# Half-height matmuls, two side by side, for the low pass of the rotary attention scores

## The chip, the cores and the metric

The kernel runs on one NeuronCore of a Trainium2 chip. The metric is the device time of one launch in microseconds (us). Engines are TensorE (PE in the profile; its weight loads are PEld), VectorE (DVE), ScalarE (ACT), GpSimd (POOL) and SyncE (SP), each with its own queue of instructions, ordered among each other by semaphores.

## What is computed

A decoder block on x of 4 x 512 x 512: multi-head attention with a low-rank latent (16 heads), a quantised feed-forward part, and a mixture of 8 experts. Each part ends in a layer norm. The change touches the attention scores alone:

```python
query = jnp.concatenate([q_nope, q_pe], -1)            # 128 + 64 per head, q_pe rotated
key_s = jnp.concatenate([k_nope, broadcast(k_pe)], -1)  # k_pe rotated, shared by all heads
scores = jnp.einsum('bhqd,bhkd->bhqk', query, key_s) * SCALE
scores = jnp.where(causal, scores, -inf)
probs = softmax(scores)
attn = jnp.einsum('bhqk,bhkd->bhqd', probs, v)
```

## The kernel before, in words

Float32 products are made from parts: every operand x is split into x_hi (rounded to the format of a fast matmul, F32R) and x_lo = x - x_hi, and a product is hi*hi + hi*lo + lo*hi (split_matmul, lines L88, L89 and L90). k_nope is folded into the query's weights, so a head's scores are a product of q (128 rows) with the latent key (key_hi, key_lo) plus a rotary product of 64 rows.

For the rotary product qr_stacked holds, for head h of a pair, 128 rows: for h = 0 the rounded query in rows 0 to 63 and its rest in rows 64 to 127; for h = 1 the halves change places. kr_hi and kr_lo hold the same 64 rows of the rotated key twice, in both halves. One matmul with kr_hi thus gives (q_hi + q_lo) * kr_hi (L567), and one with kr_lo gives (q_hi + q_lo) * kr_lo (L568).

The attention phase has 8 pairs of heads (p), and in each 8 turns s: batch s // 2, head h = s % 2. In a turn TensorE computes the scores (function scores) of four query tiles q of 128 rows; tile q sees (q + 1) * 128 keys, so its matmuls have 128, 256, 384 or 512 columns. Tile 3 lies in score bank 0, tiles 2 and 0 in bank 1, tile 1 in bank 2, and the order is 3, 2, 0, 1. For h = 0 a bf16 matmul of an identity with the mask (L570) adds the causal mask; for h = 1 VectorE adds it (L767). The semaphore score_mm counts three times per turn: after tile 3, after tiles 2 and 0, and after tile 1.

VectorE takes the row maxima (L772) as score_mm counts, ScalarE the exponentials (L684) as the maxima come, and VectorE later normalises. Meanwhile TensorE handles the turn before: it transposes the probabilities (L585) into prob_bank and score bank 2, ScalarE rounds them (pt_hi, L692), VectorE takes the rest (pt_lo, L788), and TensorE multiplies them by the values into mixed_bank (function mix, which waits for turn_lo, the count of pt_lo steps). In ScalarE's queue pt_hi of the turn before stands behind the four exponentials of this turn. Between the transposes and mix stands one front product (the next query, or in odd turns a rotary one and the output projection).

The rotated query is made once per batch and pair: TensorE (L88 to L90 into front_bank), VectorE (L754, L755), GpSimd (L865, L867), then ScalarE copies the rounded halves (L675, L676), and GpSimd subtracts them (L869, L870), which counts rope_ready; the next even turn's scores wait for that. The order is written out by hand in function pair of each engine.

Of the kernel before, what the change touches and what calls it, by code (L numbers as in the profile page):

```python
# [18 lines left out]
F32R = mybir.dt.float32r  # L19
# [3 lines left out]
ACT = mybir.ActivationFunctionType  # L23
AX_X = mybir.AxisListType.X

P = 128
B, S, D = 4, 512, 512
# [17 lines left out]
SEEN = [(q + 1) * P for q in range(QB)]  # L45


def past(engine, semaphore, count):

    if not (isinstance(count, int) and count == 0):  # L50
        engine.wait_ge(semaphore, count)
# [34 lines left out]
def split_matmul(nc, out, w_hi, w_lo, x_hi, x_lo, start, stop):  # L86

    nc.tensor.matmul(out, w_hi, x_hi, start=start, stop=False)  # L88
    nc.tensor.matmul(out, w_hi, x_lo, start=False, stop=False)  # L89
    return nc.tensor.matmul(out, w_lo, x_hi, start=False, stop=stop)  # L90
# [280 lines left out]
def attention_phase(nc, g, io):  # L371
# [4 lines left out]
    with ExitStack() as stack:  # L376
        m = Space(nc, stack)
# [9 lines left out]
        q_hi = m.sb("q_hi", [P, S], F32R)  # L387
        q_lo = m.sb("q_lo", [P, S], F32R)
        rot = m.sb("qrot", [P, S])
        rot_swapped = m.sb("qrot_swapped", [P, S])  # L390


        qr = m.sb("qr_stacked", [P, 2, S], F32R)
        probs = m.sb("probs", [P, 2, sum(SEEN)])
        neg_max = m.sb("neg_max", [P, 2, QB])
        row_sum = m.sb("row_sum", [P, 2, QB])
# [12 lines left out]
        GROUPS = ((3,), (2, 0), (1,))  # L409
# [3 lines left out]
        def score_at(q):  # L413

            bank, at = {3: (0, 0), 2: (1, 0), 0: (1, 3 * P), 1: (2, 0)}[q]
            return score[bank][:, at:at + SEEN[q]]

        def probs_at(h, q, start, size):

            at = sum(SEEN[:q]) + start  # L420
            return probs[:, h, at:at + size]

        def pt_at(x, k):

            at = sum(S - i * P for i in range(k))
            return x[:, at:at + S - k * P]

        def turned_at(k):

            bank, at = {0: (turned[0], 0), 1: (turned[1], 0), 3: (turned[1], 3 * P), 2: (score[2], 2 * P)}[k]  # L430
            return bank[:, at:at + S - k * P]
# [15 lines left out]
        score_mm = m.sem("score_mm")  # L447
# [20 lines left out]
        def front_uses(s, last):  # L468

            uses = [("rope", s // 2 + 1)] if s % 2 and not (last and s == NS - 1) else []  # L470
            if not (last and s == NS - 1):
                uses.append(("query", s + 1))
            if s in (1, 2):
                uses.append(("outw", s - 1))
            if s in (6, 7) and not last:
                uses.append(("wq", s - 6))
            return uses

        def front_index(s, last):

            return 4 + sum(len(front_uses(i, False)) for i in range(s))
# [5 lines left out]
        @block.sync  # L487
        def _(sp):
            wv_n = io["w_kv"][:, NOPE:, :].rearrange("h d c -> d h c")
            wo_n = io["w_o_t"].rearrange("(h p) n -> p h n", p=P)  # L490

            def load_outputs(p):
                sp.dma_start(raw_v[:], wv_n[:, bass.ts(p, 2), :]).then_inc(outw_in, 16)
                sp.dma_start(raw_o[:], wo_n[:, bass.ts(p, 2), :]).then_inc(outw_in, 16)

            load_outputs(0)
            with sp.Fori(1, NP) as p:
                sp.wait_ge(wq_ready, 2 * p)
                sp.wait_ge(wr_ready, p)
                load_queries(sp, g, io, p)  # L500
                sp.wait_ge(wo_ready, 2 * p)
                load_outputs(p)


        def over_pairs(engine, pair):
            pair(0, True, False)
            with engine.Fori(1, NP - 1) as p:
                pair(p, False, False)
            pair(NP - 1, False, True)

        @block.tensor
        def _(pe):
# [43 lines left out]
            def scores(p, s):  # L556
                b, h = s // 2, s % 2
                pe.wait_ge(q_ready, NS * p + s + 1)
                pe.wait_ge(rope_ready, B * p + b + 1)
                past(pe, exp_done, NG * (NS * p + s))  # L560
                for q in [q for group in GROUPS for q in group]:
                    n, tile = SEEN[q], slice(q * P, (q + 1) * P)
                    out = score_at(q)
                    keys = slice(b * S, b * S + n)
                    split_matmul(nc, out, q_hi[:, tile], q_lo[:, tile], g.key_hi[:, keys], g.key_lo[:, keys],
                                 True, False)
                    nc.tensor.matmul(out, qr[:, h, tile], g.kr_hi[:, keys], start=False, stop=False)  # L567
                    last = nc.tensor.matmul(out, qr[:, h, tile], g.kr_lo[:, keys], start=False, stop=h == 1)  # L568
                    if h == 0:
                        last = nc.tensor.matmul(out[:, q * P:n], g.ident_b[:], g.mask[:], start=False, stop=True)  # L570
                    if q != 2:
                        last.then_inc(score_mm, 1)

            def turn(j, s, parts, scored=0):

# [42 lines left out]
            def pair(p, first, last):  # L618
                for s in range(NS):
# [3 lines left out]
                    if s == 0:  # L623
                        before[0] = (p, "wq", 1)
                    scores(p, s)
                    if s % 2 == 0:
                        if back:
# [36 lines left out]
        @block.scalar  # L664
        def _(act):
            def front_one(kind, p, a, index, front=front):
                if kind == "outw":
                    act.wait_ge(front_mm, index + 1)
                    nc.scalar.activation(wo_hi[:, a, :], front[:], ACT.Copy).then_inc(outw_hi, 1)
                elif kind == "query":  # L670
                    act.wait_ge(front_mm, index + 1)
                    nc.scalar.activation(q_hi[:], front[:], ACT.Copy).then_inc(q_hi_ready, 1)
                elif kind == "rope":
                    act.wait_ge(rope_turned, B * p + a + 1)
                    nc.scalar.activation(qr[0:64, 0, :], rot[0:64, :], ACT.Copy)  # L675
                    nc.scalar.activation(qr[64:P, 1, :], rot[64:P, :], ACT.Copy).then_inc(rope_hi, 1)  # L676

            def softmax(j, h, first_two):
                if not first_two:
                    act.wait_ge(turn_mm, 3 * (j - 1))  # L680
                for i, group in enumerate(GROUPS):
                    act.wait_ge(max_ready, NG * j + i + 1)
                    for q in group:
                        last = nc.scalar.activation(probs_at(h, q, 0, SEEN[q]), score_at(q), ACT.Exp,  # L684
                                                    bias=neg_max[:, h, q:q + 1], accum_out=row_sum[:, h, q:q + 1])
                    last.then_inc(exp_done, 1)

            def turn(j, parts):
                for i in parts:
                    act.wait_ge(turn_mm, 3 * j + i + 1)  # L690
                    for k in ((0,), (1, 3), (2,))[i]:
                        last = nc.scalar.activation(pt_at(pt_hi, k), turned_at(k), ACT.Copy)  # L692
                    last.then_inc(turn_hi, 1)

            def mix(j, h):
                act.wait_ge(mix_mm, j + 1)
                nc.scalar.activation(mix_hi[:, h, :], mixed[:], ACT.Copy).then_inc(mix_hi_ready, 1)

            def pair(p, first, last):
                for s in range(NS):  # L700
                    j = NS * p + s
                    back = not (first and s == 0)
                    uses = front_uses(s, last)
                    index = FRONT * p + front_index(s, last)
                    softmax(j, s % 2, first and s < 2)
                    if back:
                        turn(j - 1, (0, 1, 2))
                    for i, (kind, a) in enumerate(uses):
                        if kind in ("rope", "query"):
                            front_one(kind, p, a, index + i)  # L710
                    if back:
                        mix(j - 1, (s - 1) % 2)
                    for i, (kind, a) in enumerate(uses):
                        if kind == "outw":
                            front_one(kind, p, a, index + i)

            for i, kind, a, bank in READ_PROLOGUE:
                front_one(kind, 0, a, i, bank)
            over_pairs(act, pair)
            turn(NS * NP - 1, (0, 1, 2))  # L720
            mix(NS * NP - 1, 1)
# [1305 lines left out]
```

## Time and profile before

| | |
|---|---|
| median of three runs | 2160.98 us (2160.35 to 2163.02) |
| profiled execution, its own time | 2163.83 us |
| its span in the profile | 2162.0 us |
| TensorE busy | 2024.0 us, 94% of the span |
| VectorE, ScalarE, GpSimd busy | 56%, 35%, 22% |
| 250 to 500 us (attention): TensorE, VectorE, ScalarE busy | 249.56, 187.62, 109.09 us |
| granted TensorE clock there | 1.00 |

The first 100 us or so are the latent phase, from there to about 912 us runs attention, to about 1120 us the quantised part, and then the experts. Matmul records overlap: the end of each is modelled, so the cost of one in a dense row is read from its start to the next one's start.

### The profile page before, as it was taken

The page shows a single profiled execution, that of the slowest core. Times are in us where ns is not written, and L with a number is a line of the kernel's source. Part 1 is how long each engine was busy: PE and PEld are TensorE (multiplying, and loading weights), DVE is VectorE, ACT ScalarE, POOL GpSimd, SP SyncE. Part 2 cuts the span into 40 slices and gives each one's busy share as a digit, 9 for nine tenths or more (in the row PEclk, how much of TensorE's full clock was granted, in tenths as well). Part 3 has the DMA queues.
Part 4 walks back from the last instruction along what each step waited for, and adds up shares of the span by engine and source line. Part 5 has one row for each costly group of instructions (what it writes and reads, how often), then busy time and mean ns, then how long its engine had stood idle before and what let it go on. Part 6 is the DMA issues. An engine that isn't in the chain of part 4 may idle for free.

```text
span 2162.0 us, 27582 instructions
## 1 busy us (share of the span) xinstructions
PE 2024.0 (94%) x9913; PEld 1673.0 (77%) x9920; DVE 1212.8 (56%) x2650; ACT 750.2 (35%) x1645; POOL 479.2 (22%) x436
## 2 busy tenths in 40 slices
PE   7699999999999999935699999999999999999997
PEld 6578888888888888833478787788877888888886
DVE  5567777777777777788553345534355322222224
ACT  5344444444444444434323232312332222212221
POOL 1211122211111222011221233123311333113330
PEclk9899999999999999967799999999999999999999
DMA  5100000000000000030202212021202111011101
GB/s 188 44 13 14 13 14 12 13 12 13 12 13 12 25 0 1 1 117 0 88 1 78 78 69 67 12 69 59 69 0 98 59 59 48 10 58 58 58 0 39
DMA packets 63938, 86.30 MB, mean 40 GB/s; under 512 B 16128, under 2 KB 28288, under 8 KB 63872
## 3 DMA queue, kind: packets, MB, share of 16 engines
q1 hardware_dynamic: 50560, 82.27, 11.1%
q10 hardware_dynamic: 13312, 3.15, 0.9%
q8 instruction: 41, 0.67, 0.1%
q14 instruction: 25, 0.20, 0.0%
HBM read 78.07 MB, written 4.19 MB: 38 GB/s over the span
## 4 chain that ended last, share of the span: by engine, by line
PE 46%; DVE 4%; ACT 1%; issue 0%; ACTq 0%; DMA 0%; SPq 0%; DVEq 0%
PE ring_bank L88 15%; PE ring_bank L90 15%; PE ring_bank L89 15%; DVE late_amax L1663 1%; PE side_bank L1465 1%; DVE ring_bank L1837 0%; PE side_bank L1415 0%; DVE h_lo L1839 0%; ACT h_hi L1637 0%; DVE xt_lo L1759 0%; DVE res L917 0%; DVE res L1694 0%; ACTq L1589 0%; DVE res L1847 0%; DVE norm_out_stats L1851 0%
## 5 line engine op out<-in xcount | busy, mean ns | idle before, releaser
L1837 DVE TENSOR_TENSOR ring_bank<-ring_bank,silu 128x512 f32<-128x512 f32 x128 | 89.3, 698 | 370.9 <-ACT silu L1635 370.8
L1635 ACT ACTIVATE silu<-ring_bank 128x512 f32<-128x512 f32 x128 | 76.5, 598 | 523.0 <-PE ring_bank L90 500.4
L1895 POOL TENSOR_TENSOR lo_gate<-raw_gate,hi_gate 128x512 fp32r<-128x512 f32 x64 | 83.1, 1299 | 747.5 <-ACT hi_gate L1550 741.9
L88 PE MATMUL ring_bank<-hi_down,h_hi 128*128 128x512 f32 x512 | 200.6, 392 | 4.6 <-DVE h_lo L1839 4.6
L88 PE MATMUL ring_bank<-xt_hi,hi_gate 128*128 128x512 f32 x512 | 204.5, 399 | 0.0
L1847 DVE SCALAR_TENSOR_TENSOR res<-ring_bank,weight,res 128x512 f32<-128x512 f32 x128 | 91.5, 748 | 196.9 <-PE ring_bank L90 196.9
L90 PE MATMUL ring_bank<-xt_hi,lo_gate 128*128 128x512 f32 x512 | 200.3, 391 | 0.0
L89 PE MATMUL ring_bank<-xt_lo,hi_gate 128*128 128x512 f32 x512 | 200.3, 391 | 0.0
L89 PE MATMUL ring_bank<-lo_down,h_hi 128*128 128x512 f32 x512 | 199.9, 390 | 0.0
L90 PE MATMUL ring_bank<-hi_down,h_lo 128*128 128x512 f32 x512 | 199.7, 390 | 0.0
L90 PE MATMUL ring_bank<-xt_hi,lo_up 128*128 128x512 f32 x512 | 199.3, 389 | 0.0
L88 PE MATMUL ring_bank<-xt_hi,hi_up 128*128 128x512 f32 x512 | 199.2, 389 | 0.0
L89 PE MATMUL ring_bank<-xt_lo,hi_up 128*128 128x512 f32 x512 | 199.2, 389 | 0.0
L684 ACT ACTIVATE probs<-score_bank,neg_max 128x512 f32<-128x512 f32 (+3 forms) x256 | 132.5, 525 | 176.1 <-DVE neg_max L772 176.1
L865 POOL TENSOR_TENSOR qrot_swapped<-qrot_swapped,sin 128x512 f32<-128x512 f32 x32 | 41.4, 1294 | 589.4 <-DVE qrot_swapped L755 589.4
L1839 DVE TENSOR_TENSOR h_lo<-ring_bank,h_hi 128x512 fp32r<-128x512 f32 x128 | 88.6, 692 | 85.2 <-ACT h_hi L1637 85.2
L772 DVE TENSOR_REDUCE neg_max<-score_bank 128x1 f32<-128x512 f32 (+3 forms) x256 | 116.9, 487 | 24.4 <-PE score_bank L570 21.1
L1637 ACT ACTIVATE h_hi<-ring_bank 128x512 fp32r<-128x512 f32 x128 | 76.7, 599 | 139.8 <-DVE ring_bank L1837 139.8
L88 PEld LDWEIGHTS ring_bank<-hi_down,h_hi 128*128 128x128 f32 x512 | 96.5, 188 | 27.1 <-DVE h_lo L1839 6.0
L788 DVE TENSOR_TENSOR pt_lo<-prob_bank,pt_hi 128x512 fp32r<-128x512 f32 (+2 forms) x192 | 86.1, 504 | 53.1 <-ACT pt_hi L692 53.1
L90 PEld LDWEIGHTS ring_bank<-xt_hi,lo_gate 128*128 128x128 f32 x512 | 96.6, 189 | 20.7
L88 PEld LDWEIGHTS ring_bank<-xt_hi,hi_gate 128*128 128x128 f32 x512 | 96.8, 189 | 20.2
(334 smaller groups left out, 4855.9 us busy)
## 6 DMA issues: line engine op xcount, KB each, us to landing
raw_gate<-in_w_g SPq DMA_DIRECT2D x16, 1024.0 KB, 5.3
raw_up<-in_w_u SPq DMA_DIRECT2D x16, 1024.0 KB, 7.5
raw_down<-in_w_d SPq DMA_DIRECT2D x16, 1024.0 KB, 5.2
res<-in_x SPq DMA_DIRECT2D x4, 1024.0 KB, 7.8
raw_o<-in_w_o_t SPq DMA_DIRECT2D x8, 512.0 KB, 3.7
out_y<-res SPq DMA_DIRECT2D x8, 512.0 KB, 5.2
x_t<-in_x_t SPq DMA_DIRECT2D x3, 1024.0 KB, 5.6
raw_q<-in_wq_nope SPq DMA_DIRECT2D x8, 384.0 KB, 3.2
```

Of the source, the lines that this page charges most:

```text
L88: nc.tensor.matmul(out, w_hi, x_hi, start=start, stop=False)
L89: nc.tensor.matmul(out, w_hi, x_lo, start=False, stop=False)
L90: return nc.tensor.matmul(out, w_lo, x_hi, start=False, stop=stop)
L684: last = nc.scalar.activation(probs_at(h, q, 0, SEEN[q]), score_at(q), ACT.Exp, bias=neg_max[:, h, q:q + 1], accum_out=row_sum[:, h, q:q + 1])
L772: last = nc.vector.tensor_reduce(neg_max[:, h, q:q + 1], score_at(q), AX_X, ALU.max, negate=True)
L788: last = nc.vector.tensor_tensor(pt_at(pt_lo, k), turned_at(k), pt_at(pt_hi, k).bitcast(F32), ALU.subtract)
L1635: nc.scalar.activation(silu[:], gate[f][:], ACT.Silu).then_inc(silu_ready, 1)
L1637: nc.scalar.activation(h_hi[:, f, :], up[f][:], ACT.Copy).then_inc(h_hi_ready, 1)
L1837: nc.vector.tensor_tensor(up[f][:], up[f][:], silu[:], ALU.mult).then_inc(h_ready, 1)
L1839: nc.vector.tensor_tensor(h_lo[:, f, :], up[f][:], h_hi[:, f, :].bitcast(F32), ALU.subtract).then_inc(h_split, 1)
L1847: nc.vector.scalar_tensor_tensor(row, down[t][:], weight[:, u * QB + t, bass.ds(e, 1)], row, ALU.mult, ALU.add).then_inc(down_added, 1)
L1895: nc.gpsimd.tensor_tensor(w_lo[which][:, at, part], raw[which][:, at, part], w_hi[which][:, at, part].bitcast(F32), ALU.subtract).then_inc ...
```

## The change

The product with kr_lo keeps only the rounded query, 64 rows instead of 128. For two query tiles at a time, (3, 2) and then (0, 1), the first four products of both tiles are issued, then their two kr_lo products of 64 rows each: one in the half of the rows in which qr_stacked has the rounded query, the other in the other half, for which a second copy of the rounded query, q_again, is kept in shifted rows. The term q_lo * kr_lo is dropped, so a part of the computation far below the others in size is left out. The masks of a pair follow both kr_lo products, and score_mm is counted by the same tiles (3, 0 and 1) at their new places. ScalarE makes q_again with two more copies per rotated query.

```diff
         qr = m.sb("qr_stacked", [P, 2, S], F32R)
+        q_again = m.sb("qr_again", [P, S], F32R)
...
-                for q in [q for group in GROUPS for q in group]:
-                    n, tile = SEEN[q], slice(q * P, (q + 1) * P)
-                    out = score_at(q)
-                    keys = slice(b * S, b * S + n)
-                    split_matmul(nc, out, q_hi[:, tile], q_lo[:, tile], g.key_hi[:, keys], g.key_lo[:, keys],
-                                 True, False)
-                    nc.tensor.matmul(out, qr[:, h, tile], g.kr_hi[:, keys], start=False, stop=False)
-                    last = nc.tensor.matmul(out, qr[:, h, tile], g.kr_lo[:, keys], start=False, stop=h == 1)
+                own, shifted = (slice(0, 64), slice(64, P)) if h == 0 else (slice(64, P), slice(0, 64))
+                for pair in ((3, 2), (0, 1)):
+                    for q in pair:
+                        n, tile = SEEN[q], slice(q * P, (q + 1) * P)
+                        keys = slice(b * S, b * S + n)
+                        split_matmul(nc, score_at(q), q_hi[:, tile], q_lo[:, tile], g.key_hi[:, keys],
+                                     g.key_lo[:, keys], True, False)
+                        nc.tensor.matmul(score_at(q), qr[:, h, tile], g.kr_hi[:, keys], start=False, stop=False)
+                    for q in pair:
+                        rows = own if q % 2 else shifted
+                        rotated = qr[own, h, :] if q % 2 else q_again[shifted, :]
+                        tile = slice(q * P, (q + 1) * P)
+                        last = nc.tensor.matmul(score_at(q), rotated[:, tile], g.kr_lo[rows, b * S:b * S + SEEN[q]],
+                                                start=False, stop=h == 1)
+                        if h == 1 and q != 2:
+                            last.then_inc(score_mm, 1)
                     if h == 0:
-                        last = nc.tensor.matmul(out[:, q * P:n], g.ident_b[:], g.mask[:], start=False, stop=True)
-                    if q != 2:
-                        last.then_inc(score_mm, 1)
+                        for q in pair:
+                            last = nc.tensor.matmul(score_at(q)[:, q * P:SEEN[q]], g.ident_b[:], g.mask[:], start=False,
+                                                    stop=True)
+                            if q != 2:
+                                last.then_inc(score_mm, 1)
...
                     act.wait_ge(rope_turned, B * p + a + 1)
+                    nc.scalar.activation(q_again[64:P, :], rot[0:64, :], ACT.Copy)
+                    nc.scalar.activation(q_again[0:64, :], rot[64:P, :], ACT.Copy)
                     nc.scalar.activation(qr[0:64, 0, :], rot[0:64, :], ACT.Copy)
                     nc.scalar.activation(qr[64:P, 1, :], rot[64:P, :], ACT.Copy).then_inc(rope_hi, 1)
```

TensorE's queue in the scores of an even turn, before: tiles 3 (bank 0), 2 and 0 (bank 1), each with its five products and its mask. The names are the bank written, then the moving and the stationary operand.

```order
L567 MATMUL score_bank0<-kr_hi,qr_stacked 128x512
L568 MATMUL score_bank0<-kr_lo,qr_stacked 128x512
L570 MATMUL score_bank0<-mask,ident_b 128x128
L88 MATMUL score_bank1<-key_hi,q_hi 128x384
L89 MATMUL score_bank1<-key_lo,q_hi 128x384
L90 MATMUL score_bank1<-key_hi,q_lo 128x384
L567 MATMUL score_bank1<-kr_hi,qr_stacked 128x384
L568 MATMUL score_bank1<-kr_lo,qr_stacked 128x384
L570 MATMUL score_bank1<-mask,ident_b 128x128
L88 MATMUL score_bank1<-key_hi,q_hi 128x128
```

And the same place after the change. The shapes are those of the output.

```order
L569 MATMUL score_bank0<-kr_hi,qr_stacked 128x512
L88 MATMUL score_bank1<-key_hi,q_hi 128x384
L89 MATMUL score_bank1<-key_lo,q_hi 128x384
L90 MATMUL score_bank1<-key_hi,q_lo 128x384
L569 MATMUL score_bank1<-kr_hi,qr_stacked 128x384
L574 MATMUL score_bank0<-kr_lo,qr_stacked 128x512
L574 MATMUL score_bank1<-kr_lo,qr_again 128x384
L580 MATMUL score_bank0<-mask,ident_b 128x128
L580 MATMUL score_bank1<-mask,ident_b 128x128
L88 MATMUL score_bank1<-key_hi,q_hi 128x128
```

The kr_lo product and the mask of tile 3 have moved behind the four full products of tile 2, and the two kr_lo products and the two masks stand side by side. Tiles 0 and 1 follow in the same manner.

ScalarE's queue in an odd turn, before: behind the last pt_hi come the copies of the rotated query, then the next query and the mix.

```order
L692 ACTIVATE pt_hi<-score_bank2 128x256 [waits pturn_mm]
L675 ACTIVATE qr_stacked<-qrot 64x512 [waits rope_turned]
L676 ACTIVATE qr_stacked<-qrot 64x512
L672 ACTIVATE q_hi<-front_bank 128x512 [waits front_mm]
L697 ACTIVATE mix_hi<-mixed_bank 128x512 [waits mix_mm]
```

And after:

```order
L705 ACTIVATE pt_hi<-score_bank2 128x256 [waits pturn_mm]
L686 ACTIVATE qr_again<-qrot 64x512 [waits rope_turned]
L687 ACTIVATE qr_again<-qrot 64x512
L688 ACTIVATE qr_stacked<-qrot 64x512
L689 ACTIVATE qr_stacked<-qrot 64x512
L683 ACTIVATE q_hi<-front_bank 128x512 [waits front_mm]
L710 ACTIVATE mix_hi<-mixed_bank 128x512 [waits mix_mm]
```

Two copies stand ahead of those whose completion GpSimd's subtractions wait for.

## Rows read from the trace of the kernel before

**Rows 1.** The page: span, busy time by engine, granted clock.
```profile
span 2162.0 us, 27582 instructions
...
PE 2024.0 (94%) x9913; PEld 1673.0 (77%) x9920; DVE 1212.8 (56%) x2650; ACT 750.2 (35%) x1645; POOL 479.2 (22%) x436
...
PEclk9899999999999999967799999999999999999999
```
**Rows 2.** Stretch in attention: busy us (x instructions) by engine, PEclk, DMA share, GB/s.
```profile
250.00:500.00 250.00, 249.56 (x1409) 213.15 (x1408) 187.62 (x447) 109.09 (x301) 48.69 (x38) 1.00 0.04 11
```
**Rows 3.** Timeline, even turn, TensorE: start, length in us, engine, line, out<-in.
```profile
434.14 0.39 PE L568 MATMUL score_bank<-kr_lo,qr_stacked 128*128 128x512 f32 x1
434.37 0.23 PE L570 MATMUL score_bank<-mask,ident_b 128*128 128x128 bf16 x1
...
435.19 0.34 PE L568 MATMUL score_bank<-kr_lo,qr_stacked 128*128 128x384 f32 x1
435.37 0.23 PE L570 MATMUL score_bank<-mask,ident_b 128*128 128x128 bf16 x1
...
435.55 0.27 PE L89 MATMUL score_bank<-key_lo,q_hi 128*128 128x128 f32 x1
...
435.89 0.27 PE L568 MATMUL score_bank<-kr_lo,qr_stacked 128*128 128x128 f32 x1
436.00 0.23 PE L570 MATMUL score_bank<-mask,ident_b 128*128 128x128 bf16 x1
...
436.60 0.28 PE L568 MATMUL score_bank<-kr_lo,qr_stacked 128*128 128x256 f32 x1
436.73 0.23 PE L570 MATMUL score_bank<-mask,ident_b 128*128 128x128 bf16 x1
...
439.89 0.48 PE L88 MATMUL mixed_bank<-pt_hi,val_hi 128*128 128x512 f32 x1
```
**Rows 4.** Timeline, the same turn, VectorE and ScalarE; in brackets the idle time before.
```profile
436.27 1.15 DVE L772 TENSOR_REDUCE neg_max<-score_bank 128x1 f32<-128x384 f32 x3 [0.94 <-PE score_bank L570]
...
437.06 0.58 ACT L684 ACTIVATE probs<-score_bank,neg_max 128x384 f32<-128x384 f32 x1 [0.92 <-DVE neg_max L772]
...
438.42 1.15 ACT L692 ACTIVATE pt_hi<-prob_bank 128x512 fp32r<-128x512 f32 x3
...
439.06 1.35 DVE L788 TENSOR_TENSOR pt_lo<-prob_bank,pt_hi 128x512 fp32r<-128x512 f32 x3 [1.64 <-ACT pt_hi L692]
```
**Rows 5.** Waits of the weight queue, 130 to 910 us: total, times, longest.
```profile
PEld mixed_bank L88 <- DVE pt_lo L788: 2.3, 6, 0.4
```
**Rows 6.** Groups by form, 150 to 1000 us: busy, mean ns of one | idle before.
```profile
L568 PE MATMUL score_bank<-kr_lo,qr_stacked 128*128 128x512 f32 x60 | 23.6, 393 | 0.0
```
**Rows 7.** Timeline, odd turn: TensorE without a mask, and ScalarE's pt_hi.
```profile
520.35 0.34 PE L568 MATMUL score_bank<-kr_lo,qr_stacked 128*128 128x384 f32 x1
...
520.59 0.28 PE L89 MATMUL score_bank<-key_lo,q_hi 128*128 128x128 f32 x1
...
524.40 1.15 ACT L692 ACTIVATE pt_hi<-prob_bank 128x512 fp32r<-128x512 f32 x3 [0.43 <-PE prob_bank L585]
```
**Rows 8.** Timeline: the rotated query's copies and subtractions, and scores that need them.
```profile
528.82 0.63 ACT L676 ACTIVATE qr_stacked<-qrot 64x512 fp32r<-64x512 f32 x1
...
530.87 1.29 POOL L870 TENSOR_TENSOR qr_stacked<-qrot,qr_stacked 64x512 fp32r<-64x512 f32 x1
...
103.63 0.76 PE L88 MATMUL score_bank<-key_hi,q_hi 128*128 128x512 f32 x1 [6.11 <-POOL qr_stacked L870]
...
534.90 0.79 PE L88 MATMUL score_bank<-key_hi,q_hi 128*128 128x512 f32 x1
```
**Rows 9.** Timeline, the turn s = 6: maxima on VectorE, mix on TensorE.
```profile
486.32 1.68 DVE L772 TENSOR_REDUCE neg_max<-score_bank 128x1 f32<-128x512 f32 x4
...
490.46 0.49 PE L88 MATMUL mixed_bank<-pt_hi,val_hi 128*128 128x512 f32 x1 [0.15 <-DVE pt_lo L788]
```

## The prediction

> **What bounds the kernel now.** I read the page first: TensorE is busy for 94% of the span and its clock is granted in full through the attention phase [rows 1]. The table by stretches then shows where the change acts: from 250 to 500 us TensorE is busy for 249.56 of 250 us, while VectorE has 187.62, ScalarE 109.09 and GpSimd 48.69 [rows 2]. The attention phase, some 800 us long, is bound by the rate at which matmuls leave TensorE's queue. It consists of 64 turns (8 head pairs, 4 batches, 2 heads), and each turn computes one set of scores. I call a turn even when h is 0 (the mask is added by TensorE) and odd when h is 1. One even turn is shown [rows 3 to 5]. The reader is to look at distances from start to start, since matmul records overlap: a record of 512 columns lasts 393 ns on average [rows 6], but its successor starts 0.23 us later [rows 3].
>
> **What the change removes: columns streamed.** Of the five products of each query tile the last one (kr_lo) is touched. Its start-to-start distances are 0.23 us (512 columns), 0.18 (384), 0.11 (128) and 0.13 (256) [rows 3], together 0.65 per turn. Afterwards the 384 run beside the 512, and the 128 beside the 256. If a pair costs what its longer member costs, 0.18 + 0.11 = 0.29 us per turn goes, 64 x 0.29 = 18.6 us; if the halves don't run side by side, 0. I take 0.15 for the first pair and 0.03 for the second: a 128-column matmul takes 0.11 us and a 256-column one 0.13, so their distance is not set by columns but by something per instruction (each loads its own weights), and that the new pair still pays twice. 64 x 0.18 = -11.5 us.
>
> The Trainium skill, "TensorE: Matmul & The Clock Gate", Part 3 (Measured speedup), has matmuls in distinct row groups start some 4 ns apart. By that the full 0.29 would go. No row of this trace has two half-height matmuls to compare with.
>
> **Masks, moved.** In even turns the mask matmuls now stand two in a row. One mask costs 0.36 us (start of the 384-column kr_lo to the start of L89 of the next tile) less 0.24 (the same without mask) [rows 3, 7] = 0.12. The second of two finds its neighbour of the same kind; I take off half of its price, twice per even turn, 0.1 x 32 = -3.2 us, between 0 and twice that.
>
> **What it adds on TensorE: switches of form.** Each turn now goes from full-height to half-height matmuls and back twice: 4 switches, 256 in all. The trace has no half-height matmul anywhere, so the price is bounded by neighbours. Below, 0: rows in which only operands and columns change follow one another without a gap. Somewhat above it is the excursion to the bf16 mask and back: 0.12 us for 128 columns, where 512 columns take 0.23, so 128 columns' worth would be 0.06; the other 0.06 is two changes of kind, 0.03 each. From above: a record lasts 0.39 and its successor starts after 0.23 [rows 3, 6], so 0.16 us of a matmul is still under way when the next one starts. If the array has to be empty before its form changes, that 0.16 is laid bare; if the next weights also can't be loaded ahead, the 0.11 of a 128-column matmul comes on top, 0.27. I take 0.10, midway between the excursion's 0.03 and the 0.16, because a half-height exit has less left to empty: 256 x 0.10 = +25.6 us, with ends 0 and 69.
>
> The Trainium skill, "TensorEngine Tiling (Array Packing)", Key Properties, states that a change of tiling mode, unlike a change of tile, drains TensorE. It speaks against this change, which changes mode 4 times a turn for two short pairs; by it the price is not 0, and without it the sum below would come to -1.9 us. This trace neither shows nor excludes it.
>
> **A wait it adds.** VectorE's maxima wait for score_mm. The second count used to come with query tile 0's mask at 436.00, 0.73 us ahead of the last mask at 436.73 [rows 3]. Now tile 0 is finished just ahead of tile 1, so the count comes about 0.05 before the last mask: 0.68 us later against the rest of TensorE's order. The first count (tile 3) is some 0.9 us later too, but VectorE is done with that tile before the second count comes. From the second count hangs a chain without gaps: three maxima (436.27), exponentials (437.06), then, in ScalarE's queue behind them, pt_hi of the turned probabilities (438.42), then pt_lo on VectorE, whose first (0.69 us of the group at 439.06) ends at 439.75 [rows 4]. TensorE's L88 into mixed_bank, which needs it, starts at 439.89 [rows 3]. Slack 0.14 us; on some turns the weight queue already waits there, 2.3 us in 6 waits [rows 5]. So 0.68 - 0.14 = 0.54, say 0.5 us of new idle on TensorE in such turns, and nothing behind it recovers that, since TensorE is the bound. Even turn s = 6 is spared: VectorE comes late from a weight split, starts its maxima at 486.32 and is itself what TensorE waits for [rows 9]. That leaves 3 even turns of 4, less the very first, which has no turn behind it: 23 x 0.5 = +11.5 us. Odd turns have room: ScalarE there waits 0.43 us for the transposes before pt_hi [rows 7], about what the later count moves it, since VectorE comes late to its first mask anyway.
>
> **ScalarE's two copies.** Per rotated query q_again takes two more copies of 64x512, 0.63 us each like L676 [rows 8], 32 x 1.26 = 40 us of ScalarE, which has over half of its time free. They stand ahead of the copies that release GpSimd's L869 and L870. L870 ends at 530.87 + 1.29 = 532.16 and the scores that need it start at 534.90 [rows 8]: slack 2.7 us, 1.4 left. Behind them in ScalarE's queue stand q_hi and mix_hi; their inputs come later. So this is hidden, 31 times. Without that cover it would cost up to 39 us. Once it is not: the very first scores wait 6.11 us for L870 [rows 8], +1.3 us.
>
> **Sum.** -11.5 - 3.2 + 25.6 + 11.5 + 1.3 = +23.7 us. The profiled execution took 2163.8 us (span 2162.0 [rows 1]), so it would become 2187.5. It lies 2.9 above the median of the three runs, 2160.98; against that, 2184.7. I forecast 2185.
>
> **Rivals.**
> (a) The array doesn't empty, the halves run side by side, the wait is as above: -1.9 us, 2159, spread 2152 to 2166. For it: no existing change of kind costs more than 0.03 us. Against it: none of them changes the height.
> (b) As (a), and the wait does not bite either, because the second count is not delayed as I think or ScalarE's order absorbs it: -1.9 - 11.5 = -13.4, 2148. With the full streaming gain 2140. This one ends on the faster side; it decides from a delay of the second count under 0.14 us. Against it are the six waits that exist already.
> (c) Emptying plus weights that can't be loaded ahead, 0.27 a switch: 69.1 - 1.9 = +67, 2228; from 0.21 a switch it is beyond 2212.
> (d) The change doesn't do what it says: the halves run one after the other and no switch costs anything: -3.2 + 11.5 + 1.3 = +9.6, 2171. For it: they follow each other in one queue and end in different banks. Here the wait alone makes it slower.
>
> **How the numbers follow.** The forecast (emptying at 0.04 to 0.16 a switch, 2169 to 2200) gets 0.42, (a) 0.22, (b) 0.10, (c) 0.11, (d) 0.15. A measurement of this kernel can tell some 0.2%, 4.3 us, from no change. Faster than 2156.7: all of (b) and 0.10 of (a), 0.20. Within: 0.12 of (a) and 0.02 of (d), 0.14. Slower: 0.42 + 0.11 + 0.13 = 0.66. The range from 2152 to 2212 leaves out (b) and nearly all of (c), 0.2 together.
>
> **What would show it.** Switches: in the profile after, the start of the first kr_lo of a pair against the kr_hi ahead of it (0.18 us for 384 columns if nothing empties, 0.28 by the forecast), and the start of what follows the pair. Side by side: the second kr_lo starting well under 0.1 us after the first, and the whole pair over in 0.25 us. The wait: idle time of TensorE at L88 into mixed_bank, released by pt_lo, some 0.5 us in 23 turns; if it is missing, that step is wrong. ScalarE: no wait of the scores for GpSimd's last step except the first. All of the difference should lie before 912 us; the phases behind are unchanged. The forecast is wrong altogether if starts across a switch keep the distances of today.

## The result: 2224.1 us, 62 us slower

| | before | after |
|---|---|---|
| median | 2162.0 us (4 runs, 2160.35 to 2165.99) | 2224.12 us (4 runs, 2221.43 to 2225.32) |
| ratio | | 1.0283, 95% interval 1.0265 to 1.0301 |
| profiled execution (its span) | 2163.83 us (2162.0) | 2225.32 us (2223.4) |

The sign was forecast, the size was not: 23.7 us were worked out, 62 came, and the range ended at 2212. The last turn of attention starts at 900.86 us before and at 963.85 after. That is 63.0 us later, where the spans differ by 61.4, so the loss lies in attention, as was said, and the phases behind it are no longer than before.

The page of the kernel after, beside [rows 1], and the stretch of [rows 2]. TensorE now has idle time in attention: 243.24 us busy of 250, where 249.56 were.

```profile
span 2223.4 us, 27646 instructions
...
PE 2061.9 (93%) x9913; PEld 1667.1 (75%) x9920; DVE 1243.2 (56%) x2650; ACT 793.7 (36%) x1709; POOL 483.7 (22%) x436
...
PEclk9799999999999999997699999999999999999999
```
```profile
250.00:500.00 250.00, 243.24 (x1306) 195.38 (x1305) 184.28 (x411) 115.22 (x301) 47.75 (x36) 1.00 0.04 14
```

An odd turn of the kernel after on TensorE (timeline; start, length, line; L574 is the half-height product, marked 64*128). It has no masks on TensorE, so the switch can be read alone.

```profile
445.95 0.34 PE L569 MATMUL score_bank<-kr_hi,qr_stacked 128*128 128x384 f32 x1
446.22 0.49 PE L574 MATMUL score_bank<-kr_lo,qr_stacked 64*128 64x512 f32 x1
446.23 0.43 PE L574 MATMUL score_bank<-kr_lo,qr_again 64*128 64x384 f32 x1
446.64 0.33 PE L88 MATMUL score_bank<-key_hi,q_hi 128*128 128x128 f32 x1
446.81 0.27 PE L89 MATMUL score_bank<-key_lo,q_hi 128*128 128x128 f32 x1
...
447.55 0.28 PE L569 MATMUL score_bank<-kr_hi,qr_stacked 128*128 128x256 f32 x1
447.76 0.33 PE L574 MATMUL score_bank<-kr_lo,qr_again 64*128 64x128 f32 x1
447.76 0.38 PE L574 MATMUL score_bank<-kr_lo,qr_stacked 64*128 64x256 f32 x1
448.08 0.50 PE L88 MATMUL front_bank<-qn_hi,wr_hi 128*128 128x512 f32 x1
```

The two of a pair start at most 0.01 us apart, so they seem to run side by side; the same-half experiment below confirms it. But the way in takes 0.27 us instead of 0.18, and from the pair to the next full-height start it is 0.42, where 512 columns alone take 0.23. The next distance, 0.17, was 0.06 before, in the odd turn of [rows 7]:

```profile
520.53 0.22 PE L88 MATMUL score_bank<-key_hi,q_hi 128*128 128x128 f32 x1
```

The even turn that follows, TensorE, then VectorE and ScalarE of the same turn, beside [rows 3, 4]:

```profile
465.83 0.38 PE L574 MATMUL score_bank<-kr_lo,qr_stacked 64*128 64x256 f32 x1
466.14 0.29 PE L580 MATMUL score_bank<-mask,ident_b 128*128 128x128 bf16 x2
...
469.22 0.38 PE L596 MATMUL score_bank<-ident,probs 128*128 128x128 f32 x2
469.95 0.51 PE L88 MATMUL mixed_bank<-pt_hi,val_hi 128*128 128x512 f32 x1 [0.35 <-DVE pt_lo L801]
```
```profile
464.90 0.69 DVE L785 TENSOR_REDUCE neg_max<-score_bank 128x1 f32<-128x512 f32 x1 [0.90 <-PE score_bank L580]
466.41 1.09 DVE L785 TENSOR_REDUCE neg_max<-score_bank 128x1 f32<-128x384 f32 x3 [0.82 <-PE score_bank L580]
...
467.20 0.58 ACT L697 ACTIVATE probs<-score_bank,neg_max 128x384 f32<-128x384 f32 x1 [0.79 <-DVE neg_max L785]
...
468.56 1.15 ACT L705 ACTIVATE pt_hi<-prob_bank 128x512 fp32r<-128x512 f32 x3
469.20 1.35 DVE L801 TENSOR_TENSOR pt_lo<-prob_bank,pt_hi 128x512 fp32r<-128x512 f32 x3 [1.70 <-ACT pt_hi L705]
```

The chain of the prediction is there: three maxima after the last masks, then exponentials, pt_hi, pt_lo, and TensorE waits. The distance from the last transposes to the mix, 0.13 us before, is 0.72.

What the prediction did not see is at the end of the odd turns. TensorE's waits between 130 and 960 us (total, times, longest); the first line belongs to even turns, the others stand at the end of odd ones (the longest, 2.4 us, in the first pair of heads):

```profile
PE mixed_bank L88 <- DVE pt_lo L801: 10.9, 30, 0.4
PE score_bank L88 <- DVE q_lo L771: 6.2, 16, 0.7
PE front_bank L530 <- DVE q_lo L771: 5.3, 8, 2.4
PE front_bank L526 <- DVE q_lo L771: 2.5, 7, 0.4
```

Turn lengths of all 64 turns (start of the scores to start of the next) sort the loss. In a pair of heads past the first, 102.1 us became 109.3. Even turns are 0.20 us longer in the scores themselves and 0.59 at the mix (s = 6: 0.19 there). Odd turns are 0.49 longer in the scores and 0.5 to 0.7 between the mix and the next scores.

### The profile page after: what moved, and what is told of

The parts are those of the page before. It is cut to its first block and busy times, and to the rows that moved or that the text cites. A ratio compares the mean times of both kernels' runs of the same rounds, so it can differ in the third digit from the quotient of the medians.

```text
span 2223.4 us, 27646 instructions
## 1 busy us (share of the span) xinstructions
PE 2061.9 (93%) x9913; PEld 1667.1 (75%) x9920; DVE 1243.2 (56%) x2650; ACT 793.7 (36%) x1709; POOL 483.7 (22%) x436
## 5 line engine op out<-in xcount | busy, mean ns | idle before, releaser
L88 PE MATMUL ring_bank<-hi_down,h_hi 128*128 128x512 f32 x512 | 200.5, 392 | 4.6 <-DVE h_lo L1852 4.6
L88 PE MATMUL ring_bank<-xt_hi,hi_gate 128*128 128x512 f32 x512 | 204.2, 399 | 0.0
L89 PE MATMUL ring_bank<-xt_lo,hi_gate 128*128 128x512 f32 x512 | 200.1, 391 | 0.0
L89 PE MATMUL ring_bank<-lo_down,h_hi 128*128 128x512 f32 x512 | 199.8, 390 | 0.0
L88 PE MATMUL ring_bank<-xt_hi,hi_up 128*128 128x512 f32 x512 | 199.2, 389 | 0.0
L89 PE MATMUL ring_bank<-xt_lo,hi_up 128*128 128x512 f32 x512 | 199.2, 389 | 0.0
L794 DVE TENSOR_SCALAR probs<-probs,row_inv 128x128 f32<-128x128 f32 (+3 forms) x256 | 127.1, 558 | 2.2
L88 PEld LDWEIGHTS ring_bank<-hi_down,h_hi 128*128 128x128 f32 x512 | 96.5, 188 | 27.1 <-DVE h_lo L1852 6.0
L88 PE MATMUL score_bank<-key_hi,q_hi 128*128 128x512 f32 (+3 forms) x256 | 98.7, 385 | 15.1 <-DVE q_lo L771 7.6
```

What stands on the lines that cost most here:

```text
L794: last = nc.vector.tensor_scalar(row, row, row_inv[:, h, q:q + 1], None, ALU.mult)
```

## The experiments

Each kernel ran on the same chip as runs of the kernel before that it is compared with. Their median was 2164.8 us beside the copies alone, the order alone, the switch alone and the changed kernel without the copies, 2164.9 beside the next four, and 2163.3 beside the last two. Given are the median, its ratio to the kernel before and the ratio's 95% interval. The diffs show the lines that matter; "..." marks what is left out.

**The copies alone.** In the kernel before:

```diff
+        q_again = m.sb("qr_again", [P, S], F32R)
...
+                    nc.scalar.activation(q_again[64:P, :], rot[0:64, :], ACT.Copy)
+                    nc.scalar.activation(q_again[0:64, :], rot[64:P, :], ACT.Copy)
                     nc.scalar.activation(qr[0:64, 0, :], rot[0:64, :], ACT.Copy)
```

> The kernel before, with the two copies into q_again added in ScalarE's queue and read by nobody; TensorE's work is unchanged. Theory A (the copies push GpSimd's two subtractions 1.26 us back, into VectorE's normalising of the probabilities, and q_lo behind it comes late for the next scores): odd turns grow by some 0.6 us, 31 x 0.6 = +19 us, 2181, with idle time of TensorE released by q_lo, and the normalising group longer than the 1.3 to 1.8 us of before. Theory B (the prediction: hidden but for the first turn, the idle time in the changed kernel being a consequence of slower scores): +1.3 us, 2163.

2183.63 us, 1.0090 (1.0074 to 1.0107): +18.8 us for work that the prediction had hidden. Odd turns grew by the same 0.5 to 0.7 us between the mix and the next scores.

**The order alone.** The changed kernel with full-height kr_lo and without q_again and its copies:

```diff
-                        last = nc.tensor.matmul(score_at(q), rotated[:, tile], g.kr_lo[rows, b * S:b * S + SEEN[q]],
+                        last = nc.tensor.matmul(score_at(q), qr[:, h, tile], g.kr_lo[:, b * S:b * S + SEEN[q]],
```

> The order of the changed kernel (pairs 3, 2 and 0, 1; kr_lo products and masks side by side; the second count of score_mm behind tile 0) with all kr_lo products at full height and no q_again. No switch of form, no copies. Theory A (the late second count alone makes the wait at mixed_bank): even turns wait 0.5 to 0.6 us there, s = 6 less, 7 to 8 x (3 x 0.55 + 0.2) = +14 us, less some 3 us for adjacent masks, 2173. Theory B (the wait comes from slower half-height products): about -3 us, 2159.

2178.30 us, 1.0063 (1.0047 to 1.0080): +13.5. The distance to the mix is 0.72 us in every even turn, exactly as in the changed kernel, so the wait does not need half-height products. The scores of even turns are 0.08 us shorter (3.27 instead of 3.35), which is the adjacent masks; those of odd turns are unchanged. One even turn of this kernel:

```profile
446.39 0.38 PE L593 MATMUL score_bank<-ident,probs 128*128 128x128 f32 x2
447.11 0.50 PE L88 MATMUL mixed_bank<-pt_hi,val_hi 128*128 128x512 f32 x1 [0.34 <-DVE pt_lo L796]
```

**The switch alone.** Old order, each kr_lo at half height by itself:

```diff
-                    last = nc.tensor.matmul(out, qr[:, h, tile], g.kr_lo[:, keys], start=False, stop=h == 1)
+                    last = nc.tensor.matmul(out, qr[own, h, tile], g.kr_lo[own, keys], start=False, stop=h == 1)
```

(own is the half of the rows in which qr_stacked has the rounded query.)

> The order of the kernel before, every kr_lo product at half height in its own rows, nothing beside it, no copies; the rest term q_lo * kr_lo is left out as in the change. 4 excursions to half height per turn, 256 in all, 8 switches a turn, no other difference. Theory A (each excursion costs what the changed kernel's trace shows over the longer member: 0.2 to 0.28 us): +51 to +72 us, about 2222. The prediction's price (0.10 a switch): 512 x 0.10 = +51 us, 2213, the lower end of the same. Theory B (only having two forms in flight beside each other costs, not the switch): 0, 2162.

2241.86 us, 1.0356 (1.0339 to 1.0373): +77 us, more than either figure expected. There are 512 switches, 0.150 us each. The scores grew by 1.07 us in even turns and 1.45 in odd ones, that is 0.27 and 0.36 per excursion (once to half height and back). Elsewhere in the turns only s = 6 moved: its distance to the mix fell from 0.53 us to 0.13, presumably since the longer scores give VectorE time to catch up. So 0.150 is a little low as the price of a switch; the scores alone give 0.157. An odd turn of this kernel (L569 is the half-height product there):

```profile
451.19 0.39 PE L568 MATMUL score_bank<-kr_hi,qr_stacked 128*128 128x512 f32 x1
451.50 0.49 PE L569 MATMUL score_bank<-kr_lo,qr_stacked 64*128 64x512 f32 x1
451.92 0.44 PE L88 MATMUL score_bank<-key_hi,q_hi 128*128 128x384 f32 x1
452.20 0.34 PE L89 MATMUL score_bank<-key_lo,q_hi 128*128 128x384 f32 x1
```

The way in is 0.31 instead of 0.23, the way out 0.42 instead of 0.23, and the next distance (L88 to L89) 0.28 instead of 0.17.

**The changed kernel without the copies.** The second tile of a pair takes the other half of qr_stacked as it is, at the same cost:

```diff
-                        rotated = qr[own, h, :] if q % 2 else q_again[shifted, :]
+                        rotated = qr[rows, h, :]
```

> The changed kernel without q_again and its copies; the second tile of each pair takes the other half of qr_stacked as it is, which is the rest and not the rounded query, so its low product is another number, at the same cost. Theory A (the copies cost the odd turns 0.6 us): 2224 - 31 x 0.63 - 1.3 = 2203. Theory B (copies hidden, the odd turns' idle time comes with slower scores): 2223. Both expect the scores' own stretch of TensorE to stay 0.20 us longer than before in even turns and 0.49 in odd ones.

2201.44 us, 1.0174 (1.0157 to 1.0191). The copies cost 22.7 us in the changed kernel (2224.12 less 2201.44, from runs at different times). No wait at q_lo is left in the profile, and the scores are as long as with the copies (3.55 and 3.68 us in even and odd turns, measured from L89; before 3.35 and 3.19).

**Both tiles of a pair in the same half.** The changed kernel, also without q_again and its copies:

```diff
-                        rows = own if q % 2 else shifted
-                        rotated = qr[own, h, :] if q % 2 else q_again[shifted, :]
+                        rows = own
+                        rotated = qr[own, h, :]
```

> As the changed kernel, but both tiles of a pair take their low product in the same half of the rows (their own), so nothing can run side by side; no q_again, no copies. Theory A (the halves do run side by side, and a pair costs its longer member plus one excursion): the section of the scores grows by the shorter member against the run without copies, 0.18 + 0.11 = 0.29 us a turn, 2201 + 64 x 0.29 = 2220. Theory B (the halves never overlapped, the equal start times are only those of issue): the same time as the run without copies, 2201.

2221.27 us, 1.0272 (1.0255 to 1.0289), 19.8 us above the changed kernel without the copies. The four executions of this kernel lie between 2218.8 and 2224.6 us and the other ran on another chip, so the turn lengths are the better measure: 0.29 us a turn, just the shorter members' columns. So side by side saves all of the shorter member. And against the order alone, from which this kernel differs only in half height: 2221.27 less 2178.30 = 43.0 us, 0.168 us for each of 256 switches (turn lengths: 0.169).

Is it the switch that costs, or a half-height product as such? A pair of this kernel, recorded as one row, and what follows it in an odd turn:

```profile
386.55 0.67 PE L573 MATMUL score_bank<-kr_lo,qr_stacked 64*128 64x512 f32 x2
387.15 0.33 PE L88 MATMUL score_bank<-key_hi,q_hi 128*128 128x128 f32 x1
```

The two take 0.60 us, 0.18 more than the 0.42 of 512 columns alone. That is what 384 columns cost at full height, so a half-height product behind another is not dear. The price belongs to the changes of height.

**The copies behind those that GpSimd waits for**, in the changed kernel and in the one before, with a semaphore of their own:

```diff
-                    nc.scalar.activation(q_again[64:P, :], rot[0:64, :], ACT.Copy)
-                    nc.scalar.activation(q_again[0:64, :], rot[64:P, :], ACT.Copy)
                     nc.scalar.activation(qr[0:64, 0, :], rot[0:64, :], ACT.Copy)
                     nc.scalar.activation(qr[64:P, 1, :], rot[64:P, :], ACT.Copy).then_inc(rope_hi, 1)
+                    nc.scalar.activation(q_again[64:P, :], rot[0:64, :], ACT.Copy)
+                    nc.scalar.activation(q_again[0:64, :], rot[64:P, :], ACT.Copy).then_inc(again_ready, 1)
...
```

> The changed kernel with q_again's two copies put behind the two that GpSimd waits for, and a semaphore of their own for TensorE. ScalarE does the same work ahead of q_hi. Theory A (what costs is GpSimd's shift by 1.26 us into VectorE's normalising): as without copies, 2201 to 2203, no idle time at q_lo. Theory C (ScalarE's own time ahead of q_hi makes q_lo late): 2224 as before.

2205.06 us, 1.0195 (1.0178 to 1.0212), 19.1 us below the changed kernel. A pair of heads past the first takes 106.8 us, against 106.7 without the copies and 109.3 with them ahead.

> The same on the kernel before: the two copies added behind the two that GpSimd waits for, all matmuls and their order as before. Theory A: 2162 to 2165, against 2184 with the copies ahead. Theory C: 2184. Both expect ScalarE 40 us busier.

2165.50 us, 1.0004 (0.9994 to 1.0013). The same ScalarE work in the same stretch costs nothing that a measurement can tell as soon as GpSimd isn't shifted. ScalarE's own time is ruled out.

**GpSimd short, copies ahead.** The kernel before with the copies ahead, and both subtractions cut to 64 columns, so that the rest of the low half stays zero:

```diff
-                nc.gpsimd.tensor_tensor(qr[64:P, 0, :], rot[0:64, :], qr[0:64, 0, :].bitcast(F32), ALU.subtract)
+                nc.gpsimd.tensor_tensor(qr[64:P, 0, 0:64], rot[0:64, 0:64], qr[0:64, 0, 0:64].bitcast(F32), ALU.subtract)
...
```

> The kernel before with the two copies ahead, which took 2184, and GpSimd's two subtractions cut from 512 to 64 columns (the rest of the low half stays 0, a part of the computation left out). If VectorE's normalising is slow because GpSimd's subtractions run beside it (theory A), the group falls back to about 1.3 us in odd turns and the time to 2160 to 2165, although ScalarE's copies are still ahead and GpSimd still starts late. If it is slow for another reason (ScalarE's copies beside it, or the late start of GpSimd as such), it stays at 2184.

2163.72 us, 0.9996 (0.9986 to 1.0005). GpSimd starts just as late, yet nothing is lost. The end of an odd turn, first in the kernel after, then in this one (timelines; POOL are the subtractions, probs<-probs is VectorE's normalising, x4):

```profile
457.40 1.28 POOL L882 TENSOR_TENSOR qr_stacked<-qrot,qr_stacked 64x512 fp32r<-64x512 f32 x1 [2.76 <-ACT qr_stacked L689]
457.97 2.82 DVE L794 TENSOR_SCALAR probs<-probs,row_inv 128x128 f32<-128x128 f32 x4
458.74 1.44 POOL L883 TENSOR_TENSOR qr_stacked<-qrot,qr_stacked 64x512 fp32r<-64x512 f32 x1
460.72 0.68 DVE L771 TENSOR_TENSOR q_lo<-front_bank,q_hi 128x512 fp32r<-128x512 f32 x1
461.52 1.12 PE L530 MATMUL front_bank<-raw_o,raw_v 128*128 128x512 f32 x2 [0.42 <-DVE q_lo L771]
```
```profile
457.24 0.32 POOL L872 TENSOR_TENSOR qr_stacked<-qrot,qr_stacked 64x64 fp32r<-64x64 f32 x1 [2.77 <-ACT qr_stacked L679]
457.62 0.32 POOL L873 TENSOR_TENSOR qr_stacked<-qrot,qr_stacked 64x64 fp32r<-64x64 f32 x1
457.81 1.27 DVE L784 TENSOR_SCALAR probs<-probs,row_inv 128x128 f32<-128x128 f32 x4
459.69 0.69 DVE L761 TENSOR_TENSOR q_lo<-front_bank,q_hi 128x512 fp32r<-128x512 f32 x1 [0.60 <-ACT q_hi L673]
```

Four operations that take 1.27 us alone take 2.82 when GpSimd's two lie over them. The durations of those four in the kernel after (source view: minimum, median, maximum in ns):

```profile
L794 DVE TENSOR_SCALAR probs<-probs,row_inv x4: 340/632/1448, 458.0 to 460.3; 128x128 f32<-128x128 f32 x1, 128x256 f32<-128x256 f32 x1, 128x384 f32<-128x384 f32 x1, 128x512 f32<-128x512 f32 x1
```

Two of the four are held up, and each ends just after a subtraction of GpSimd does. The one of 128 columns takes 791 ns, from 457.97 to 458.76; GpSimd's first is done at 458.68. The one of 384 columns takes 1448 ns, and the last starts behind it at 460.3; GpSimd's second is done at 460.18. In the kernel with short subtractions the longest of the four takes 482 ns. q_lo stands behind them in VectorE's queue, and TensorE needs q_lo.

**The second count early.** Order as changed for tiles 3 and 2 at full height, tile 0 moved beside tile 1:

```diff
-        GROUPS = ((3,), (2, 0), (1,))
+        GROUPS = ((3,), (2,), (0, 1))
...
-            bank, at = {3: (0, 0), 2: (1, 0), 0: (1, 3 * P), 1: (2, 0)}[q]
+            bank, at = {3: (0, 0), 2: (1, 0), 0: (2, 2 * P), 1: (2, 0)}[q]
-                for pair in ((3, 2), (0, 1)):
+                for pair in ((3, 2), (0,), (1,)):
...
-                        if h == 1 and q != 2:
+                        if h == 1 and q != 0:
...
-                            if q != 2:
+                            if q != 0:
```

> Full height and no copies; tiles 3 and 2 as in the changed order, then tile 0 and tile 1 one after the other. Tile 0's scores lie beside tile 1's in score bank 2, so that the second count of score_mm can come with tile 2, ahead of tiles 0 and 1. If the wait at mixed_bank hangs on the place of the second count (theory A), the 15 us of the order alone go, the distance from the last transposes to the mix falls from 0.72 back to 0.13 us in the even turns, and adjacent masks keep some 0.04 us in 32 turns: 2160 to 2163, no difference that can be told from before. If it hangs on the late first count (tile 3), 2175.

2161.30 us, 0.9995 (0.9987 to 1.0004). The distance to the mix is back at 0.13 us in turns s = 0, 2 and 4, so the place of the second count makes the wait, and not the first count, which is as late as in the changed kernel. In s = 6 it stays at 0.62 (0.53 before), where VectorE is late by its own work.

**The idea at its best.** That layout, the pair 3 and 2 at half height side by side, 0 and 1 at full height, copies behind:

> The idea of the change without its two side effects: the pair 3 and 2 at half height side by side, tiles 0 and 1 at full height, q_again's copies behind, the second count with tile 2. One excursion per turn is left, and it saves 0.18 us of streaming. By the pieces measured (an excursion costs 0.27 us in even turns with a mask behind it and 0.36 in odd ones) it costs 0.09 and 0.18 us net: 64 x 0.135 = +9 us, 2170. If the price of a switch were what the prediction took (0.10, 0.20 per excursion), +1 us, 2163.

2172.77 us, 1.0044 (1.0031 to 1.0057). With both side effects gone one excursion per turn still costs more than the 384 columns it hides: the scores are 0.11 us longer in even turns and 0.21 in odd ones than in the run just above. None of the kernels beats the one before by more than a measurement can tell.

## Why the prediction was wrong, step by step

| step | predicted | measured (medians) | turn lengths, 8 pairs of heads | by |
|---|---|---|---|---|
| columns streamed | -11.5 | -19.8 | -18.8 | same half against side by side |
| adjacent masks and late second count | -3.2 + 11.5 = +8.3 | +13.5 | +12.6 | order alone |
| 256 switches | +25.6 | +43.0 | +43.4 | same half against order alone |
| ScalarE's two copies | +1.3 | +18.8 to +22.7 | +20.2 | copies alone; change without them |
| the whole change | +23.7 | +62.1 | +57.4 | |

The four medians add up to 56 to 59, and what is missing is about the 3 us by which the kernel before differs between 2162.0 and 2164.8. The turn lengths are those past the first pair of heads; the first grew by more, as told below.

**"So this is hidden, 31 times" is the step that failed in kind.** The slack of 2.7 us between L870 and the next scores is real, and in no turn past the first did the scores wait for GpSimd. But the text asked only who waits for GpSimd's result, not what runs beside GpSimd. A shift of 1.26 us laid the subtractions over VectorE's normalising. The trace of before already showed the edge of this: the four operations took 1.27 us in even turns and 1.76 in this odd one, where L870 ran until 532.16 [rows 8].

```profile
531.48 1.76 DVE L781 TENSOR_SCALAR probs<-probs,row_inv 128x128 f32<-128x128 f32 x4
```

The Trainium skill, "SBUF — State Buffer", SBUF: two separate sides, says that VectorE in its two-port modes and GpSimd share one pair of ports as an exclusive lock, held for a whole instruction. The operations of 791 and 1448 ns, each ending just after one of GpSimd's, agree with that; whether it is this lock or another shared path the runs don't tell.

**The switches were the term that was most undersized.** 0.10 us was taken between ends of 0 and 0.27; measured are 0.168 in pairs and 0.150 alone (0.157 by the scores). The reason for going below 0.16 ("a half-height exit has less left to empty") was the wrong way round: the way out costs more than the way in. That both prices lie near the 0.16 us of a matmul still under way does not show that this is what they consist of, because the rows show a second thing, which the text had priced for rival (c) alone. A kr_lo product with its weight load (PEld), in the kernel before, then the loads at a way in and a way out in the one after:

```profile
443.49 0.19 PEld L568 LDWEIGHTS score_bank<-kr_lo,qr_stacked 128*128 128x128 f32 x1
443.71 0.39 PE L568 MATMUL score_bank<-kr_lo,qr_stacked 128*128 128x512 f32 x1
```
```profile
446.22 0.18 PEld L574 LDWEIGHTS score_bank<-kr_lo,qr_stacked 64*128 64x128 f32 x1 [0.25 <-issue]
446.64 0.19 PEld L88 LDWEIGHTS score_bank<-key_hi,q_hi 128*128 128x128 f32 x1 [0.23 <-issue]
```

Before, the load starts 0.05 to 0.24 us ahead of its matmul; at the switches of the kernel after, at 446.22 and 446.64, it starts with its matmul. From 215 to 805 us all recorded loads at switches do so, within 0.01 us, in the kernel after and in the switch alone. So the next weights are not loaded ahead across a change of height. That alone need not be dear: the loads of the bf16 masks of the kernel before start with their matmuls as well, and a mask costs 0.12 us in all. How much of the price is the late load and how much the array running empty, the runs don't tell; the emptying itself is not seen. The Trainium skill, "TensorEngine Tiling (Array Packing)", Key Properties, states such a drain for a change of mode; a price on each of the 256 and 512 switches agrees with it.

**Streaming** was undersized too, but this term is a saving. 0.29 us a turn was saved (0.31 by the medians), against 0.18 taken and 0.29 as the upper bound; the caution about the short pair was unfounded. This hid part of the other errors: switches and wait came 23 us dearer than forecast, the first three rows of the table together only 14. The Trainium skill's 4 ns between starts in distinct row groups ("TensorE: Matmul & The Clock Gate", Part 3, Measured speedup) agrees with the 0.01 us seen here.

**The wait** was right in its mechanism: place, releaser and chain are as described. It was 0.59 us in three of four even turns instead of 0.5. The fourth, s = 6, was not spared: its distance to the mix had been 0.53 and became 0.72. The masks gave 0.08 us per even turn, 2.6 us in all, beside the 3.2 taken (half of 0.12 twice would have been 3.8).

**The first wait** was right: it was 7.4 us after 6.11, and 6.1 in the kernels without the copies or with them behind. Behind it the first pair of heads grew by 10.3 us, 3 more than each later pair. Part of that may be the clock. The stretch from 103 to 113 us, first in the kernel before, then after (the number after GpSimd's is the granted clock as a share of 2.4 GHz):

```profile
103.00:113.00 10.00, 8.15 (x33) 6.29 (x33) 3.23 (x8) 2.85 (x9) 0.48 (x1) 0.73 0.24 74
```
```profile
103.00:113.00 10.00, 6.79 (x25) 5.11 (x25) 3.03 (x8) 3.07 (x5) 2.52 (x2) 0.50 0.24 72
```

0.50 is the level of 1.2 GHz throughout, where before the clock rose within the stretch. TensorE had been idle for 7.4 us ahead of the first scores after, and for 6.1 before. But the longer wait is not needed for it: the switch alone, with the wait of 6.1, has 0.50 in this stretch too, and the copies alone, with 7.4, have 0.60. The other experiments lie between 0.66 and 0.86, and their first scores start between 102.3 and 106.5 us, so the stretch does not cover quite the same work in each. This stays open.

**The rivals.** None held as a whole. (c) had a condition right, weights that are not loaded ahead, but its 0.27 a switch is above both measured prices. (a) and (d) lacked the price of the switches, (d) also the halves running side by side, and (b) lacked the wait as well. Without the copies the changed kernel took 2201.44 us, inside the range; the copies took the time out of it.

## What to carry to other kernels

Half-height matmuls side by side save all of the shorter one's columns, but each change between full and half height cost 0.15 to 0.17 us here. By an estimate from these runs an excursion must hide 0.27 to 0.39 us (0.39 in odd turns of the last experiment, its 0.21 and the 0.18 that it hides), some 600 to 870 columns at 0.23 us for 512, to break even; the 128 to 384 columns hidden here were too few. Several half-height products in one excursion, enough to pay, were not run. When instructions are added ahead of a release, follow the released engine to where it now runs, and ask what it runs beside, not only who waits for its result: GpSimd moved by 1.26 us cost TensorE 0.6 us in every odd turn through VectorE, and the same copies two places later were free. When products are reordered, look at the first count that a consumer starts from, and move the layout so that it can stay early.

## What the runs showed of the hardware that was not expected

- The way out of half height is dearer than the way in: after a lone 512-column product in an odd turn it is 0.42 us to the next start instead of 0.23, and the next distance is another 0.11 longer, where the way in adds 0.08.
- Across a change of height the next weights are not loaded ahead: at every switch recorded from 215 to 805 us the load starts within 0.01 us of its matmul, where the load of kr_lo starts 0.05 to 0.24 us ahead in the kernel before.
- A half-height product behind another in the same half costs no more than at full height: 0.18 us for 384 columns.
- An excursion costs less where a mask stands behind the half-height product: 0.27 us in even turns, 0.36 in odd ones.
- Two half-height matmuls in different halves and into different banks start within 0.01 us of each other and cost what the longer costs.
- VectorE's four scalings of 128 to 512 columns in SBUF, 1.27 us alone, took 2.82 us beside two GpSimd subtractions of 1.28 and 1.44 us; two of the four ended just after one of GpSimd's did.
